# A transformer block on one core: head 0's rope by a second projection, weights split in pieces, expert coefficients picked by a product, new step orders

**Profile.** The page is one execution under the profiler, slowest core; times in us unless marked ns, Lnnn a source line. Parts: engine busy times, 40 slices in busy tenths (PEclk is TensorE's granted clock), DMA queues, the critical chain, the costliest instruction groups (busy, mean ns, idle before and its releaser), DMA issues.

```text
span 457.0 us, 7557 instructions
## 1 busy us (share of the span) xinstructions
PE 421.3 (92%) x2484; PEld 363.4 (80%) x2484; DVE 377.5 (83%) x820; ACT 354.8 (78%) x781; POOL 317.7 (70%) x331
## 2 busy tenths in 40 slices
PE   4658799999999999999999999999999889889995
PEld 2537588898989888889898898989897768767883
DVE  5775888999888888798888989898988677898974
ACT  1654698989898898989898988998897896366442
POOL 4313587789999989798887788898999834430400
PEclk9877899999999999999999999999999999999998
DMA  8612213222222212131223122222122300000001
GB/s 280 203 24 48 58 35 70 47 47 48 46 47 47 60 40 62 26 71 40 55 47 70 27 66 48 47 47 47 46 47 48 111 0 1 0 2 23 14 11 46
DMA packets 16390, 24.02 MB, mean 53 GB/s; under 512 B 2528, under 2 KB 7136, under 8 KB 16352
## 3 DMA queue, kind: packets, MB, share of 16 engines
q1 hardware_dynamic: 15456, 21.96, 19.3%
q0 software_dynamic: 320, 1.05, 0.6%
q10 hardware_dynamic: 576, 0.53, 0.5%
HBM read 5.71 MB, written 1.05 MB: 15 GB/s over the span
## 4 chain that ended last, share of the span: by engine, by line
PE 68%; DVE 10%; POOL 8%; ACT 8%; DMA 3%; issue 2%; SPq 0%; DVEq 0%; ACTq 0%
PE ps L1020 54%; PE ps L1034 13%; POOL turned L523 2%; ACT probsT_hi L671 2%; POOL probs L534 2%; ACT probs L644 2%; DMA swapped<-sin_part 1%; DMA ident<-in_ident_in 1%; POOL q_lo L528 1%; POOL attnT L554 1%; DVE turned L840 1%; ACT ps L659 1%; PE ps L1106 1%; ACT hT L624 1%; DVE probs L940 1%
## 5 line engine op out<-in xcount | busy, mean ns | idle before, releaser
L534 POOL TENSOR_SCALAR probs<-probs,inv_sum 128x128 f32<-128x128 f32 (+7 forms) x128 | 95.7, 751 | 48.5 <-DVE inv_sum L855 48.5
L869 DVE TENSOR_TENSOR probsT_lo<-ps,probsT_hi 128x512 fp32r<-128x512 f32 (+1 forms) x192 | 103.2, 551 | 18.1 <-ACT probsT_hi L671 17.9
L644 ACT ACTIVATE probs<-ps,neg_max 128x128 f32<-128x128 f32 (+7 forms) x128 | 95.5, 746 | 23.4 <-DVE neg_max L850 22.1
L850 DVE TENSOR_REDUCE neg_max<-ps 128x1 f32<-128x128 f32 (+7 forms) x128 | 95.6, 747 | 15.1 <-PE ps L1020 14.8
L1034 PE MATMUL ps<-ident,probs 128*128 128x128 f32 x592 | 95.0, 274 | 5.3 <-DVE probsT_lo L869 1.8
L671 ACT CAST probsT_hi<-ps 128x512 fp32r<-128x512 f32 (+1 forms) x192 | 89.8, 477 | 11.7 <-PE ps L1034 11.7
L1034 PEld LDWEIGHTS ps<-ident,probs 128*128 128x128 f32 x592 | 72.0, 140 | 19.2 <-DVE probsT_lo L869 3.6
L1020 PE MATMUL ps<-k_hi,q_hi 128*128 128x128 f32 (+2 forms) x192 | 76.2, 397 | 11.0 <-ACT ps L659 6.3
L523 POOL TENSOR_TENSOR turned<-turned,swapped 128x512 f32<-128x512 f32 x60 | 77.3, 1289 | 10.1 <-DMA swapped<-sin_part 10.1
L1020 PE MATMUL ps<-k_hi,q_lo 128*128 128x128 f32 (+2 forms) x192 | 67.1, 350 | 0.0
L1020 PE MATMUL ps<-k_lo,q_hi 128*128 128x128 f32 (+2 forms) x192 | 66.9, 349 | 0.0
(11 more groups left out here) (148 smaller groups left out, 905.7 us busy)
## 6 DMA issues: line engine op xcount, KB each, us to landing
swapped<-sin_part SPq DMA_DIRECT2D x124, 128.0 KB, 2.3
out_dram<-rows SPq DMA_DIRECT2D x4, 256.0 KB, 2.3
probs<-in_w_qk SPq DMA_DIRECT2D x1, 896.0 KB, 11.0
tables<-in_w_gate_up SPq DMA_DIRECT2D x1, 640.0 KB, 4.0
rows<-in_x SPq DMA_DIRECT2D x2, 256.0 KB, 4.1
tables<-in_cos_t SPq DMA_DIRECT2D x1, 512.0 KB, 6.5
tables<-in_sin_t SPq DMA_DIRECT2D x1, 512.0 KB, 7.9
probs<-in_w_vT POOLq DMA_DIRECT2D x1, 512.0 KB, 9.1
```

The source lines that it names most:

```text
L534: pool.tensor_scalar(probs[:, t % 4, 0:w], probs[:, t % 4, 0:w], inv_sum[:, t:t + 1], 1.0, ALU.mult, ALU.mult).then_inc(probs_ready, 1)
L644: act.activation(probs[:, t % 4, 0:w], score_pair(t)[:, at:at + w], ACT.Exp, bias=neg_max[:, t:t + 1], accum_out=row_sum[:, t:t + 1]).then ...
L850: dve.tensor_reduce(neg_max[:, t:t + 1], score_pair(t)[:, at:at + (t + 1) * P], AX.X, ALU.max, negate=True).then_inc(max_ready, 1)
L869: dve.tensor_tensor(lo, bank_of(unit)[:, 0:k * P].rearrange("p (j i) -> p j i", i=P), hi.bitcast(F32), ALU.subtract).then_inc(ring_done, 1)
```

**Timings so far.**

| | before |
|---|---|
| time, median of 3 runs | 459.06 us (458.96 to 459.35) |
| the profiled execution: its time, its span | 458.81 us, 457.0 us |
| PE busy | 421.3 us (92%), 2484 matmuls |
| PEld busy | 363.4 us (80%) |
| DVE busy | 377.5 us (83%) |
| ACT busy | 354.8 us (78%) |
| POOL busy | 317.7 us (70%) |
| chain that ended last, by engine | PE 68%, DVE 10%, POOL 8%, ACT 8%, DMA 3%, issue 2% |
| mean granted TensorE clock | 0.975 of full speed |

**Computes.**

```python
mod = (silu(c) @ wmod).reshape(2, 6, 1, 128)            # shift, scale, gate, twice; 1 + scale below
h = layernorm(x) * (1 + ca) + sa                         # x: 2 x 1024 x 128
q, k = rope(h @ w_aq), rope(h @ w_ak); v = h @ w_av      # 8 heads of 128
p = softmax(causal(q k^T / 128))
x = x + ga * sum_heads(p v w_ao)
h = layernorm(x) * (1 + cb) + sb
coef = top2(softmax(h @ router))                         # 8 experts of 64, and one shared of 128
x = x + gb * (sum_e coef_e * (silu(h Wg_e) * (h Wu_e)) Wd_e + shared(h))
```

**Patch.** Four things are changed. Head 0's rope takes its swapped halves from a second projection with swapped weight columns (new step R, subtracted) where it had a DMA between partitions; the scale 1/128 moves from the weights into the q chunks' rope products. The weights of q and k are loaded and split in hi and lo head by head (step e), and the value weights through the ring (w). The coefficients of the experts are turned once per half batch (c) and spread by a product with a matrix of ones and zeros (C). The orders are written out for every engine in `FIRST`, `CHANGE` and `LAST`; the repeated stage is left for heads 3 to 5 and 10 to 12. Small bf16 products of zeros (p) stand in TensorE's first steps. With the orders come moves between engines: the last O and the second layer norm's modulation go to VectorE, the hi split of the expert weights to GpSimd.

```diff
+FIRST = {
+    "PE": """
+K 0; p 0; L 0 0; L 0 1; p 1; p 2; Q 0 0; R 0 0; Q 0 1; Q 0 2; R 0 1; R 0 2; Q 0 3; K 5; Q 1 0; S 0 0; S 0 1; R 0 3
+Q 1 1; S 0 2; w 0; w 1; S 0 3; T 0 0 0; T 0 1 0; V 0 0; V 0 1; S 0 4; S 0 5; Q 1 2; T 0 2 0; T 0 3 0; S 0 6; T 0 4 0
...
+LAST = {
+    "PE": """
...
+T 15 5 0; T 15 5 1; A 15 0 1; T 15 6 0; A 15 0 2; U 0; A 15 0 3; T 15 6 1; T 15 7 0; T 15 7 1; U 1; F 1 0; A 15 1 0
+A 15 1 1; A 15 1 2; A 15 1 3; A 15 1 4; c 0; A 15 1 5; A 15 1 6; c 1; A 15 1 7; C 1; U 2; F 1 1; D 0; U 3; D 1; C 2
+C 3; U 4; U 5; D 2; C 4; L 3 0; U 6; L 3 1; D 3; D 4; E 1; C 6; U 7; C 7; D 5; U 8; D 6; B 0; U 9; C 8; C 9; U 10; c 2
...
+C 13; C 14; D 11; U 15; C 16; C 17; D 12; C 18
+U 16; D 13; U 17; D 14; U 18; D 15; U 19; C 19; D 16; D 17; D 18; D 19; B 2; B 3
...
 def written(engine):
...
+    yield from steps(FIRST[engine])
+    for n in range(3, 6):
+        yield from stage(engine, n)
+    yield from steps(CHANGE[engine])
+    for n in range(10, 13):
+        yield from stage(engine, n)
+    yield from steps(LAST[engine])
...
+KEPT = (8, 6, 4)
...
-            def split_rest():
-                pool.wait_ge(wqk_hi_ready, 2)
-                pool.tensor_tensor(wqk[1][:, 1:H, :], st_qk[:, 1:H, :], wqk[0][:, 1:H, :].bitcast(F32),
+            def split_head(h):
+                pool.wait_ge(wqk_hi_ready, h)
+                pool.tensor_tensor(wqk[1][:, h, :], st_qk[h], wqk[0][:, h, :].bitcast(F32),
                                    ALU.subtract).then_inc(wqk_ready, 1)
...
-            def spread_coef(i):
...
+            def pick_rows():
+
+                wait_tile(pool, exp_ready, B * H - 1, 0)
+                high, low = (view(ident[0:2 * E, :], [[2, EPAIRS], [1, 2], [0, P // 2]], at) for at in (0, E))
+                pool.tensor_tensor(pick.rearrange("p g (e d) -> p g e d", e=2), high, low, ALU.add).then_inc(pick_ready, 1)
...
-                dve.tensor_tensor(sin_at[slot], bank_of(unit), sin_sb[:, cols], ALU.mult)
-                dve.tensor_tensor(turned_at[slot], bank_of(unit), cos_sb[:, cols], ALU.mult).then_inc(ring_done, 1)
+                if n > 0:
+                    rope_product(unit, sin_at[slot], sin_sb[:, cols])
+                rope_product(unit, turned_at[slot], cos_sb[:, cols]).then_inc(ring_done, 1)
+
+            def rope_product(unit, to, table):
+
+                if unit[2] % 2:
+                    return dve.tensor_tensor(to, bank_of(unit), table, ALU.mult)
+                return dve.scalar_tensor_tensor(to, bank_of(unit), SM, table, ALU.mult, ALU.mult)
...
             def first_add(c):
-                unit = ("Q", 0, c)
-                wait_ring(dve, ring_done, unit)
-                dve.wait_ge(halves_swapped[c], 32)
-                dve.tensor_tensor(turned_at[c], turned_at[c], swapped_at[c], ALU.add).then_inc(first_rotated, 1)
+
+                wait_ring(dve, ring_done, ("R", 0, c))
+                dve.tensor_tensor(turned_at[c], turned_at[c], sin_at[c], ALU.subtract).then_inc(first_rotated, 1)
...
+            def take_last(n, k):
+                part = attnT[:, n // H, cols_of(k)]
+                dve.wait_ge(outT_filled, NBLK * n + k + 1)
+                dve.wait_ge(outT_added, added(n - 1, k))
+                dve.scalar_tensor_tensor(part, ps[:, OUT_BANK, :], mod_all[:, GATE, n // H:n // H + 1], part,
+                                         ALU.mult, ALU.add).then_inc(outT_taken, 1)
...
+            def keep_busy(k):
+                if k == 0:
+                    pe.wait_ge(idle_ready, 1)
+                for i in range(KEPT[k]):
+
+
+                    ins = pe.matmul(ps[:, i % 4 if k == 0 else 3, :], idle[:, 0:P], idle, start=True, stop=True)
+                if k == 0:
+                    ins.then_inc(banks_marked, 1)
...
+                elif kind == "R":
+                    _, c = of
+                    half = slice(D * (c % 2), D * (c % 2) + D)
+                    ins = product(bank, w_swapped, hT_hl, lambda a: a[:, half], lambda a: a[:, cols_of(c // 2)])
...
                 elif kind == "C":
-                    c = coef_index(of[0])
-                    pe.wait_ge(coef_spread, c + 1)
-                    ins = turn(bank, [coef_buf(c)[:, t, :] for t in range(TPB)])
+                    if of[0] == 1:
+                        pe.wait_ge(pick_ready, 1)
+                    wait_ring(pe, ring_done, ("c", of[0] // PAIRS))
+                    ins = pe.matmul(bank, pick[:, group(of[0])[2], :], coef_rows(of[0] // PAIRS), start=True, stop=True)
+                elif kind == "c":
+                    b, k = divmod(of[0], NBLK)
+                    pe.wait_ge(route_steps, ROUTE * (b + 1))
+                    for t in range(TPB):
+                        ins = pe.transpose(bank[0:2 * E, P * t:P * (t + 1)], coef_parts[:, b, TPB * k + t, :].bitcast(F32),
+                                           ident[:])
...
-            def mark_banks():
-
-
-                pe.wait_ge(x_loaded[0], 16)
-                for bank in (0, 2):
-                    ins = pe.matmul(ps[:, bank, :], ident[:], rows[:, 0, 0:TPB, :], start=True, stop=True)
-                ins.then_inc(banks_marked, 1)
```

More of the change, by code:

```diff
@@ L24 @@
 EPS = 1e-5
-ROUTE = 13
+ROUTE = 15
 BLOCK = 512
@@ L104 @@
[L104 to L134, removed]
@@ L137, in steps @@
-def steps(text, n):
-    for step in text.replace("\n", ";").split(";"):
[L139 to L153, removed]
@@ L156, in put @@
[L156 to L165, removed]
-def written(engine):
[L169 to L175, removed]
+    (3, 0): "e 5",
@@ new lines @@
+    (3, 1): "Z 1",
+    (3, 4): "r 1",
+    (4, 0): "e 6; y 1 0",
+    (4, 2): "y 1 1",
+    (4, 4): "y 1 2",
+    (4, 6): "y 1 3",
+    (5, 0): "e 7",
+    (5, 1): "y 1 4",
+    (5, 3): "y 1 5",
+    (5, 5): "y 1 6",
+    (5, 6): "y 1 7",
+    (10, 1): "F 0 0",
+    (11, 1): "F 0 1",
+    (11, 3): "M 2 0",
+    (11, 5): "M 2 1",
+    (12, 1): "Z 2",
+    (12, 4): "r 2",
+}
+FIRST = {
+    "PE": """
+K 0; p 0; L 0 0; L 0 1; p 1; p 2; Q 0 0; R 0 0; Q 0 1; Q 0 2; R 0 1; R 0 2; Q 0 3; K 5; Q 1 0; S 0 0; S 0 1; R 0 3
@@ new lines @@
+Q 3 1; T 1 7 1; S 2 3; T 2 0 0; A 1 1 0; A 1 1 1; S 2 4; T 2 1 0; Q 3 2; T 2 2 0; S 2 5; Q 3 3; S 2 6; T 2 3 0
+A 1 1 2; S 2 7; A 1 1 3; T 2 4 0; A 1 1 4; A 1 1 5; A 1 1 6; A 1 1 7; T 2 4 1; Q 4 0
+""",
+    "DVE": """
+M 0 0; M 0 1; Z 0 0; Z 0 1; Y 0 0; K 0; Y 0 1; W 1; L 0 0; L 0 1; Q 0 0; R 0 0; Q 0 1; a 0 0; Q 0 2; R 0 1; R 0 2
+a 0 1; Q 0 3; l 0 0; l 0 1; Q 1 0; S 0 0; a 0 2; S 0 1; I 0 0; R 0 3; Q 1 1; l 0 2; S 0 2; I 0 1; a 0 3; w 0; w 1
+S 0 3; T 0 0 0; I 0 2; l 0 3; K 6; I 0 3; T 0 1 0; S 0 4; V 0 0; V 0 1; S 0 5; I 0 4; Q 1 2; T 0 2 0; S 0 6; I 0 5
@@ new lines @@
+X 2 0; T 1 5 1; h 2 3; T 1 6 0; P 2 2; V 1 1; T 1 6 1; X 2 1; T 1 7 0; P 2 3; O 1 0; X 2 2; P 2 4; T 1 7 1; h 3 0
+T 2 0 0; X 2 3; T 2 1 0; P 2 5; X 2 4; T 2 2 0; P 2 6; h 3 1; X 2 5; P 2 7; T 2 3 0; X 2 6; h 3 2; P 3 0; T 2 4 0
+X 2 7; P 3 1
+""",
+    "POOL": """
+r 0 0; r 0 1; e 1; N 0 0; N 0 1; e 2; a 1 0; N 0 2; a 1 1; N 0 3; l 1 0; N 0 4; e 3; l 1 1; N 0 5; a 1 2; N 0 6; l 1 2
+a 1 3; N 0 7; l 1 3; a 2 0; N 1 0; l 2 0; N 1 1; a 2 1; N 1 2; l 2 1; N 1 3; a 2 2; N 1 4; l 2 2; N 1 5; N 1 6; a 2 3
@@ new lines @@
+N 1 7; l 2 3; a 3 0; N 2 0; O 1 0; N 2 1; N 2 2; l 3 0; a 3 1; N 2 3; l 3 1; N 2 4; a 3 2; N 2 5; e 4; l 3 2
+""",
+}
+CHANGE = {
+    "PE": """
+T 5 5 0; S 6 0; V 3 0; T 5 5 1; S 6 1; V 3 1; A 5 0 0; T 5 6 0; T 5 6 1; A 5 0 1; A 5 0 2; T 5 7 0; S 6 2; T 5 7 1
+A 5 0 3; Q 7 1; S 6 3; T 6 0 0; A 5 1 0; Q 7 2; L 1 0; S 6 4; T 6 1 0; A 5 1 1; S 6 5; A 5 1 2; Q 7 3; A 5 1 3
+T 6 2 0; A 5 1 4; S 6 6; T 6 3 0; S 6 7; T 6 4 0; A 5 1 5; A 5 1 6; Q 8 0; A 5 1 7; V 3 2; T 6 4 1; S 7 0; A 6 0 0
+T 6 5 0; A 6 0 1; T 6 5 1; T 6 6 0; S 7 1; A 6 0 2; T 6 6 1; T 6 7 0; A 6 0 3; S 7 2; Q 8 1; V 3 3; L 1 1; A 6 1 0
@@ new lines @@
+I 9 2; S 9 4; I 9 3; T 9 0 0; Q 10 2; T 9 1 0; S 9 5; I 9 4; S 9 6; I 9 5; T 9 2 0; Q 10 3; T 9 3 0; S 9 7; T 9 4 0
+Q 11 0
+""",
+    "ACT": """
+T 5 4 1; T 5 5 0; O 4 1; V 3 0; T 5 5 1; X 6 0; X 6 1; V 3 1; P 6 2; T 5 6 0; T 5 6 1; h 6 3; T 5 7 0; P 6 3; T 5 7 1
+O 5 0; X 6 2; T 6 0 0; h 7 0; P 6 4; X 6 3; P 6 5; L 1 0; T 6 1 0; h 7 1; X 6 4; P 6 6; X 6 5; P 6 7; T 6 2 0; h 7 2
+T 6 3 0; X 6 6; P 7 0; T 6 4 0; X 6 7; O 5 1; V 3 2; P 7 1; T 6 4 1; h 7 3; T 6 5 0; X 7 0; T 6 5 1; P 7 2; T 6 6 0
@@ new lines @@
+X 9 1; T 8 7 1; O 8 0; P 9 3; X 9 2; V 4 3; P 9 4; h 10 0; X 9 3; T 9 0 0; P 9 5; X 9 4; T 9 1 0; P 9 6; h 10 1
+T 9 2 0; X 9 5; P 9 7; T 9 3 0; X 9 6; h 10 2; P 10 0; T 9 4 0; X 9 7; P 10 1
+""",
+    "POOL": """
+N 5 6; N 5 7; a 6 3; N 6 0; a 7 0; l 6 3; O 4 1; N 6 1; l 7 0; a 7 1; N 6 2; N 6 3; l 7 1; a 7 2; N 6 4; l 7 2; a 7 3
+N 6 5; N 6 6; N 6 7; O 5 0; l 7 3; a 8 0; N 7 0; O 5 1; N 7 1; O 6 0; a 8 1; N 7 2; l 8 0; N 7 3; l 8 1; N 7 4; N 7 5
+a 8 2; l 8 2; N 7 6; a 8 3; N 7 7; l 8 3; a 9 0; N 8 0; O 6 1; N 8 1; l 9 0; a 9 1; N 8 2; N 8 3; l 9 1; a 9 2; N 8 4
@@ new lines @@
```

(155 more changed lines are left out.)

227 lines of the change are left out of this document (133 added, 94 removed), and 9 rows, old and new, of the table PUT.

**After the run.** New time over old: 0.9583, so faster.

The changed kernel took 439.86 us (median of 4 runs, 437.79 to 441.76) against 459.01 us (458.54 to 459.35), a ratio of 0.9583 with a 95% interval of 0.9538 to 0.9627: 19.2 us faster. The profiled execution took 439.85 us, its span is 438.1 us.

The account below looks back on a forecast made before the run. TensorE was taken to bound the middle, 60 to 330 us. Gains of 9 us (start), 5 us (end) and 1.6 us (coefficients), about 15.5 us, gave 443.5 us, between 436 and 451.5 us.

Parts of the forecast that it names:

- the larger half: Start of the kernel, 10 to 60 us: 9 us of the forecast gain of about 15.5 us.
- TensorE full in the middle: From 60 to 330 us TensorE is busy 269.12 of 270 us; no new order gains more than 0.9 us there.
- The start: Between 10 and 60 us: some 14 us leave the chain, part is taken back; 9 us gained, higher clock included.
- bank marking: At the start, first tiles wait behind two fp32 bank-marking products of 3.78 us; short bf16 products ahead of the data replace them.
- DMA swaps: At the start, a half-swapping DMA, about 3 us with issue, twice on the chain; four extra projections replace it.
- VectorE add of 4.20 us: At the start, one add, neighbours 0.6 us, while GpSimd splits seven heads' weights; seven short splits replace the long one.
- The clock: At the start, mean granted clock 0.80 between 10 and 60 us; a higher clock is included in the 9 us.
- The end: Between 330 and 410 us: batch 1's layer norm and routing run under batch 0's experts, about 5 of 8.6 us idle.
- The coefficients: Experts: 16 steps, each one 0.23 us product for four transposes of 0.44, plus 16 transposes of 0.11; about 1.6 us gained.
- The strongest way to slower: Ten of sixteen heads each misplace a step by about 2 us: 20 us lost, near 463 us; slower by over 0.2%: 0.05.

**Why the prediction was right, and where it was not.**

The forecast was 443.5 us, faster, between 436 and 451.5; measured were 439.9 us, 19.2 us less than before where 15.5 us were forecast. Direction, range and place (both ends, not the middle) were right. The reason given for the larger half was not.

**TensorE full in the middle, nothing to win at the batch change: right.** From 60 to 330 us TensorE is busy 268.94 of 270 us after the change, 269.12 before. Across the batch change, whose order was rewritten, the lead over the kernel before grew by 0.7 us, from 14.3 to 15.0 us between head 5 and head 10.

**The start, forecast 9 us: measured 14.5 us at head 1's first row maximum, and mostly for another reason.** The forecast summed what left the chain: bank marking (3.78 us), DMA swaps (about 3 us, twice), a VectorE add of 4.20 us held off by a GpSimd weight split. These were there, but each was small in the time. The marking let the first transposes begin at 10.72 us, just as the last of the rows they take became ready (10.75 us), so by estimate at most 1 us of its 3.78 us could be won. With the DMA put back into the changed kernel it took 440.9 us, within the runs' scatter; with the long split alone cut in pieces, the kernel before gained 2.3 us. With every new part kept and heads 0 to 2 in the old order, the kernel took 456.4 us: 16.5 of the 19.2 us were gone, and head 1's first row maximum came 12.1 us later than with the new order (the rest of the 16.5 lies behind it, and half clock has a share in it, by estimate at most 9 us). **The main cause is the order of steps in heads 0 to 2.** In the old order head 1's first projections, and VectorE's rope products on them, came behind head 0's first transpose: TensorE was done with the first projection at 32 us, VectorE came to it at 36.5 us, and head 1's swap DMA, which fetches the swapped halves for rope, was issued at 38 us. GpSimd, which works its list in order, waited for it until 42.1 us with head 0's normalising behind it. In the new order GpSimd has that DMA at 30.8 us, and from 35.5 to 60 us TensorE is never short of work. With only these two projections, and the steps that hang on them, put back, the kernel took 447.5 us, 7.7 us more; the other moves of the order share the rest, and no run here splits them further.

**The step that failed** is the one that counted the removed waits as a sum and left the order out. Order and parts need each other. In the kernel before, moving the two projections ahead gained only 2.5 us in time and 3.8 us at head 1; in its trace they wait 2.2 us for the long split, and the scores still wait up to 4.1 us (3.6 before) for banks that the values' split holds. The new parts in the old order gained 2.4 us at head 1. Together, with the other moves, they gained 14.5 us.

**The clock was counted in, without a price.** Before, 20.5 us between 14 and 52 us ran at half clock with 17.6 us of TensorE work in them: at most 8.8 us lost. After, none at the start. It is mostly an effect of the waits: with the bf16 products kept but the old order, some 14 us ran at half clock there; without the products in the new order 3.4 us did, and head 1 came 2.0 us later, where an unchanged start scattered by 1.4 us.

**The end, forecast 5 us from the experts' start: 4.6 us, but two heads earlier.** They were won in heads 14 and 15. With the expert weights' hi split and the second modulation put back on ScalarE, 1.5 of the 4.6 us went; the rest lies in the order or in the last O's move to VectorE, which no run separates. From the last row maximum to the end the kernel takes 80.0 us, 78.7 before, and batch 1's routing, which was to start earlier under batch 0's experts, begins 33.2 us after the last row maximum, 32.2 before. TensorE's idle time did shrink there (5.7 us, 9.8 before), but 6.7 us at half clock cost about 3.35 us.

**The coefficients, forecast 1.6 us gained: mis-sized, by the rows about even or a loss of up to 1.6 us.** The forecast took 0.23 us for a pick, a product's pace inside a run of its like. A pick stands alone between other steps and takes 0.33 to 0.43 us of the chain at full clock, against 0.44 for the four transposes; 16 of them save 0.2 to 1.8 us, and the 16 new turns cost 1.8. No run put the transposes back, so what this is worth in the time is not shown.

**The strongest way to slower,** fixed orders that each misplace a step in the full stretch, did not happen: the stretch stayed full.

**What to carry to other kernels.**

Where engines work fixed lists, look in the ramp for the latency (here a DMA between partitions) that an in-order engine waits for with other work behind it, and start it a phase earlier, in the list of every engine that feeds it; that can be worth more than taking latencies off the chain one by one. A sum of the waits on today's chain says what is there, not what the time falls by: test the new parts in the old order and the new order with the old parts before crediting either. A product's pace in a dense run is no price for one that stands alone.

**What the runs showed of the hardware.**

A VectorE add with both inputs in SBUF, begun 0.32 us after a GpSimd subtract of 3.96 us that reads SBUF, took 4.20 us where its neighbours take 0.6, and ended 0.56 us after the subtract; with that subtract in seven operations it took 0.83 to 0.96 us, and GpSimd needed 6.63 us for the same work. The Trainium skill says in "SBUF — State Buffer", section "Who interferes with whom", that a VectorE instruction with two SBUF inputs contends with a GpSimd instruction that reads SBUF, that the shared pair of ports is an exclusive lock, and that the order of issue decides who is blocked; the traces agree.

The weights of a pick lie on 16 partitions; their load, 128 columns, took 182 ns (median), against 188 to 189 ns for the scores' weights of 128 columns on 128 partitions. The weights of a turn, 16 columns on 128 partitions, took 89 ns, those of the other transposes with 128 columns 140 ns. The Trainium skill says in "TensorE: Matmul & The Clock Gate", section "LDWEIGHTS (loading the stationary operand)", that a load's time follows the columns and not the rows; the trace agrees.

The four runs of the changed kernel have spans of 436.0, 438.1, 438.1 and 440.0 us at mean granted clocks of 0.996, 0.992, 0.992 and 0.988: the scatter goes with the clock, about 2 us for each 0.004. The profiled runs with the new end all have at least one stretch at half clock among the experts, 3.4 to 10.2 us long; the kernel before and its two variants, with the old end, have none there. In the changed kernel TensorE had been idle for 1.74 us just ahead, and then ran 16 router products of 8 columns. Why the old end, with the same products, was spared was not tried and stays open.
